# GELU outputs split into two 16-bit parts ahead of the transpose, and transposed by DMA

## The edit

The clipped GELU output stays in the layout of tokens on partitions. ScalarE copies the whole 2048-column row to f16, VectorE subtracts that from the f32 row and writes the second f16 part, and the sync queue moves each part with a transposing DMA from SBUF to SBUF: eight transfers of 128 x 2048 f16. TensorE's transposes of h are gone, and the first block of a tile's projection waits for both transfers. The scaling is done in place, so it waits for `square`. The orders on ScalarE, VectorE and the sync queue are changed with it; `finish` of all tiles comes behind the last `low_h`.

```diff
-        hq = bs[:, 1:3, :]
+        pair = bs[:, 1:3, :].rearrange("p r f -> p (r f)").bitcast(F16).rearrange("p (r v f) -> p r v f", r=2, v=2)
...
-                for i in range(TILES):
+                def store(i):
                     for j, (_, cols) in enumerate(out_pieces(i)):
                         sp.wait_ge(res_done, i + j + 1)
                         sp.dma_start(out_t[:, i, cols], xo[:, i, cols]).then_inc(out_done, 16)
+
+                def turn(i):
+
+                    if i >= 2:
+                        sp.wait_ge(o_full, i - 1)
+                    sp.wait_ge(h_hi_ready, i + 1)
+                    sp.dma_start_transpose(hi[:, i % 2].rearrange("p (q t) -> p q t", t=P), pair[:, i % 2, 0]).then_inc(h_hi_in[i], 16)
+                    sp.wait_ge(h_lo_ready, i + 1)
+                    sp.dma_start_transpose(lo[:, i % 2].rearrange("p (q t) -> p q t", t=P), pair[:, i % 2, 1]).then_inc(h_lo_in[i], 16)
+
+                for i in range(TILES):
+                    turn(i)
+                for i in range(TILES):
+                    store(i)
...
                 def hi_x(i):
-                    t = t_of["x", i]
-                    act.wait_ge(t_full, t + 1)
-                    nc.scalar.activation(xhi[:, i], bank(t), ACT.Copy).then_inc(hi_done, 1)
-
-                def hi_h(i, k):
-                    t = t_of["h", i, k]
-                    act.wait_ge(t_full, t + 1)
-                    nc.scalar.activation(hi[:, i % 2, k * 512:(k + 1) * 512], bank(t), ACT.Copy).then_inc(hi_done, 1)
+                    act.wait_ge(t_full, i + 1)
+                    nc.scalar.activation(xhi[:, i], bank(i), ACT.Copy).then_inc(hi_done, 1)
+
+                def hi_h(i):
+                    act.wait_ge(hq_ready, i + 1)
+                    if i >= 2:
+                        act.wait_ge(h_hi_in[i - 2], 16)
+                    nc.scalar.activation(pair[:, i % 2, 0], hb[i], ACT.Copy).then_inc(h_hi_ready, 1)
...
-                centre(1)
+                square(0)
                 gelu(2, 0)
                 hi_x(3)
+                centre(1)
                 gelu(2, 1)
-                square(0)
                 gelu(2, 2)
                 gelu(2, 3)
+                hi_h(0)
+                gelu(3, 0)
+                square(1)
+                gelu(3, 1)
                 centre(2)
-                for k in range(NB):
-                    gelu(3, k)
-                    hi_h(0, k)
-                    if k == 1:
-                        signs_on_act(act, CG + 2, raw[CG + 2])
+                gelu(3, 2)
+                signs_on_act(act, CG + 2, raw[CG + 2])
+                gelu(3, 3)
+                hi_h(1)
                 centre(3)
-                square(1)
-                for i in range(1, TILES):
-                    for k in range(HT):
-                        hi_h(i, k)
-                        if i + 1 < TILES and k == 1:
-                            square(i + 1)
+                square(2)
+                square(3)
+                hi_h(2)
+                hi_h(3)
...
-                def free_bank(t):
-                    if t < IN_TB:
-                        before = t - 2
-                    elif t < IN_TB + HT:
-
-                        pe.wait_ge(gelu_done, (TILES - 1) * NB + t - IN_TB + 1)
-                        return
-                    else:
-                        before = t - HT
-                    if before >= 0:
-                        pe.wait_ge(hi_done, before + 1)
-                        pe.wait_ge(lo_done, before + 1)
-
                 def transpose_x(i):
-                    t = t_of["x", i]
-                    free_bank(t)
+                    if i >= 2:
+                        pe.wait_ge(hi_done, i - 1)
+                        pe.wait_ge(lo_done, i - 1)
...
-                def transpose_h(i, k):
-                    t = t_of["h", i, k]
-                    free_bank(t)
-                    pe.wait_ge(hq_ready, 2 * i + k // 2 + 1)
-                    for a in range(4):
-                        q = k * 4 + a
-                        m = nc.tensor.transpose(bank(t)[:, a * P:(a + 1) * P], hq[:, i % 2, q * P:(q + 1) * P], ident[:, :])
+                        m = nc.tensor.transpose(bank(i)[:, a * P:(a + 1) * P], xq[:, i, a * P:(a + 1) * P], ident[:, :])
                     m.then_inc(t_full, 1)
...
                 def project(i, k):
@@ -1023,8 +1018,9 @@
                         pe.wait_ge(gam_ready, 5)
                     if k == 0 and i >= 2:
                         pe.wait_ge(res_done, i - 1)
-                    pe.wait_ge(hi_done, t_of["h", i, k] + 1)
-                    pe.wait_ge(lo_done, t_of["h", i, k] + 1)
+                    if k == 0:
+                        pe.wait_ge(h_hi_in[i], 16)
+                        pe.wait_ge(h_lo_in[i], 16)
                     for acc, cols in out_pieces(i):
                         for v, part in enumerate((hi, lo)):
...
                 for k in range(NB):
                     z(3, k)
-                    transpose_h(0, k)
                 for i in range(TILES):
                     for k in range(HT):
                         project(i, k)
-                        if i + 1 < TILES:
-                            transpose_h(i + 1, k)
...
-                def quantise_h(i):
+                def absmax_h(i):
...
                     link(nc.vector.reciprocal(t[:, HK:HK + 1], t[:, HA:HA + 1]))
+
+                def quantise_h(i):
+
+                    dve.wait_ge(squared, i + 1)
+                    nc.vector.tensor_scalar(hb[i], hb[i], tiny[:, i, HK:HK + 1], QB, ALU.mult, ALU.min).then_inc(hq_ready, 1)
+
+                def low_h(i):
+                    dve.wait_ge(hq_ready, i + 1)
+                    dve.wait_ge(h_hi_ready, i + 1)
                     if i >= 2:
-
-                        dve.wait_ge(t_full, t_of["h", i - 2, HT - 1] + 1)
-                    for j in range(2):
-                        half = slice(j * HALF, (j + 1) * HALF)
-                        nc.vector.tensor_scalar(hq[:, i % 2, half], hb[i][:, half], t[:, HK:HK + 1], QB,
-                                                ALU.mult, ALU.min).then_inc(hq_ready, 1)
-
-                def low_part(t, hi_part, lo_part):
-
-                    dve.wait_ge(hi_done, t + 1)
-                    nc.vector.scalar_tensor_tensor(lo_part, bank(t), -QB, hi_part, ALU.max, ALU.subtract).then_inc(lo_done, 1)
+                        dve.wait_ge(h_lo_in[i - 2], 16)
+                    nc.vector.scalar_tensor_tensor(pair[:, i % 2, 1], hb[i], -QB, pair[:, i % 2, 0],
+                                                   ALU.max, ALU.subtract).then_inc(h_lo_ready, 1)
 
                 def low_x(i):
-                    low_part(t_of["x", i], xhi[:, i], xlo[:, i])
-
-                def low_h(i, k):
-                    low_part(t_of["h", i, k], hi[:, i % 2, k * 512:(k + 1) * 512], lo[:, i % 2, k * 512:(k + 1) * 512])
+
+                    dve.wait_ge(hi_done, i + 1)
+                    nc.vector.scalar_tensor_tensor(xlo[:, i], bank(i), -QB, xhi[:, i], ALU.max, ALU.subtract).then_inc(lo_done, 1)
...
                 quantise_x(3)
+                absmax_h(0)
+                low_x(3)
                 quantise_h(0)
-                low_x(3)
                 signs_on_dve(dve, CG + 1, raw[CG + 1])
+                absmax_h(1)
+                low_h(0)
+                signs_on_dve(dve, CG + 3, raw[CG + 3])
                 quantise_h(1)
-                low_h(0, 0)
-                low_h(0, 1)
-                signs_on_dve(dve, CG + 3, raw[CG + 3])
-                low_h(0, 2)
-                low_h(0, 3)
+                absmax_h(2)
+                low_h(1)
                 quantise_h(2)
-                for i in range(1, TILES):
-                    for k in range(HT):
-                        low_h(i, k)
-                    if i == 1:
-                        quantise_h(3)
-                    finish(i - 1)
-                finish(TILES - 1)
+                absmax_h(3)
+                quantise_h(3)
+                low_h(2)
+                low_h(3)
+                for i in range(TILES):
+                    finish(i)
```

More of the change, by code:

```diff
@@ L338, in build @@
         hq_ready = sem("hq_ready")
+        h_hi_ready = sem("h_hi_ready")
+        h_lo_ready = sem("h_lo_ready")
+        h_hi_in = [sem(f"h_hi_in{i}") for i in range(NT)]
+        h_lo_in = [sem(f"h_lo_in{i}") for i in range(NT)]
         t_full = sem("t_full")
@@ L357, in build @@
         RX, QX, SX, RH, SH, HSCR, HMAX2 = 14, 15, 16, 17, 18, 19, 23
-        transposed = [("x", i) for i in range(TILES)] + [("h", i, k) for i in range(TILES) for k in range(HT)]
-        t_of = {what: n for n, what in enumerate(transposed)}
-        IN_TB = TILES + HT
         OUT_CUT = D // 2
         def bank(t):
-            return tb[:, t % 2] if t < IN_TB else zb[:, (t - IN_TB) % HT]
+            return tb[:, t % 2]
         def out_pieces(i):
@@ L977, in z @@
                     if k == 0:
```

(30 more changed lines are left out.)

## What the kernel has to compute

```python
x = x + attn(layernorm(x))       # a selective scan, 16 states, ahead of the change
x = x + ffn(layernorm(x))        # the part that the change touches

def bitlinear(x, w):             # x: tokens x channels
    xn = (x - mean(x)) / sqrt(var(x) + 1e-6)
    gamma = max(abs(xn))         # over each token's row
    x_hat = clip(xn * 128 / gamma, -128 + 1e-6, 128 - 1e-6) * gamma / 128
    return x_hat @ ternarize(w).T            # w of -g, 0 or g

def ffn(x):
    h = gelu(bitlinear(x, w_fc))             # 512 -> 2048
    return bitlinear(h, w_proj)              # 2048 -> 512
```

## Baseline

| | |
|---|---|
| median of 3 runs | 265.45 us (265.36 to 274.66) |
| profiled execution, its own time | 264.97 us |
| its span, slowest core (all 8: 261.7 to 263.2) | 263.2 us |
| mean granted TensorE clock of that core | 0.987 |
| TensorE matmuls busy | 226.8 us, 86% |
| VectorE busy | 234.2 us, 89% |
| ScalarE busy | 193.7 us, 74% |
| GpSimd busy | 173.5 us, 66% |
| TensorE busy between 225 and 255 us of the span | 30.0 of 30 us |
| VectorE busy in the same 30 us | 21.1 us |
| ScalarE busy in the same 30 us | 17.4 us |

### Profiler output for the unedited kernel

The page is one execution under the profiler, slowest core; times in us unless marked ns, Lnnn a source line. Parts: engine busy times, 40 slices in busy tenths (PEclk is TensorE's granted clock), DMA queues, the critical chain, the costliest instruction groups (busy, mean ns, idle before and its releaser), DMA issues. The chain is left out here.

```text
span 263.2 us, 4528 instructions; the slowest of 8 cores (261.7 to 263.2 us)
## 1 busy us (share of the span) xinstructions
PE 226.8 (86%) x1560; PEld 175.3 (67%) x1560; DVE 234.2 (89%) x367; ACT 193.7 (74%) x312; POOL 173.5 (66%) x189
## 2 busy tenths in 40 slices
PE   5789699677995869779898898988999998899995
PEld 5538586467885769669687796975754444555574
DVE  3679999999999997999999999999999799879431
ACT  1159599798984669999897988989707899895210
POOL 4214999987969950599989999888387884040100
PEclk9999999999999959999999999999999999999999
DMA  7889500000000009999300000000000000000202
GB/s 166 258 296 292 164 0 9 0 0 1 2 1 0 2 0 228 291 296 326 139 0 4 0 2 0 0 2 1 4 0 0 0 2 1 0 0 0 82 13 69
DMA packets 4672, 17.47 MB, mean 66 GB/s; under 512 B 1237, under 2 KB 1493, under 8 KB 2986
## 3 DMA queue, kind: packets, MB, share of 16 engines
q1 hardware_dynamic: 4650, 17.18, 21.7%
HBM read 16.09 MB, written 1.09 MB: 65 GB/s over the span
## 5 line engine op out<-in xcount | busy, mean ns | idle before, releaser
L526 POOL TENSOR_TENSOR pp<-hh,cb 128x512 f32<-128x512 f32 (+1 forms) x62 | 73.6, 1217 | 21.1 <-DVE hh L1250 19.8
L635 ACT ACTIVATE w<-dsum,neg_a 128x512 f32<-128x512 f32 x64 | 42.2, 713 | 13.8 <-DVE w L1224 13.0
L901 PE MATMUL y<-ident,pp 128*128 128x128 f32 x256 | 42.0, 282 | 10.4 <-POOL pp L526 6.6
L635 ACT ACTIVATE w<-delta,neg_a 128x512 f32<-128x512 f32 x64 | 44.9, 713 | 7.2 <-DVE hh L1250 7.0
L874 PE MATMUL dbu<-dg,dut 128*128 128x128 f32 x256 | 35.5, 288 | 10.6 <-DVE w L1224 8.6
L1250 DVE TENSOR_TENSOR_SCAN hh<-w,hst,aux 128x512 f32<-128x512 f32 (+1 forms) x40 | 42.8, 1099 | 0.8 <-POOL pp L526 0.5
L874 PEld LDWEIGHTS dbu<-dg,dut 128*128 128x128 f32 x256 | 32.4, 200 | 14.2 <-issue 7.6
L901 PEld LDWEIGHTS y<-ident,pp 128*128 128x128 f32 x256 | 27.9, 141 | 20.2 <-POOL pp L526 17.7
L1250 DVE TENSOR_TENSOR_SCAN hh<-w,hst,dbu 128x512 f32<-128x512 f32 (+1 forms) x32 | 36.8, 1189 | 0.2 <-PE dbu L882 0.2
L874 PE MATMUL aux<-dg,dut 128*128 128x128 f32 x256 | 33.9, 281 | 1.3 <-DVE w L1224 1.3
L644 ACT ACTIVATE bs<-dut,bt 128x512 f32<-128x512 f32 x48 | 33.8, 709 | 0.0
(11 more groups left out here) (178 smaller groups left out, 403.2 us busy)
## 6 DMA issues: line engine op xcount, KB each, us to landing
cb<-in_w_pieces SPq DMA_DIRECT2D x4, 1024.0 KB, 10.0
cb<-c_dram SPq DMA_DIRECT2D x4, 1024.0 KB, 11.6
xl<-in_x_lead SPq DMA_DIRECT2D x4, 256.0 KB, 4.1
xo<-in_x_own SPq DMA_DIRECT2D x2, 512.0 KB, 8.8
hh<-b_dram SPq DMA_DIRECT2D x1, 1024.0 KB, 8.3
work_lead<-in_w_pieces SPq DMA_DIRECT2D x1, 1024.0 KB, 13.8
dsum<-in_w_pieces SPq DMA_DIRECT2D x1, 1024.0 KB, 16.9
xl<-in_w_pieces SPq DMA_DIRECT2D x1, 1024.0 KB, 19.1
```

What stands on the lines that cost most here:

```text
L526: nc.gpsimd.tensor_tensor(pp[:, r % 4, lo:hi], hh[:, r % 4, lo:hi], cb[:, n // per, n % per * CH + lo:n % per * CH + hi], ALU.mult).then_i ...
L635: nc.scalar.activation(da[:, g % DA], source, ACT.Exp, scale=neg_a[:, a, n:n + 1]).then_inc(exp_ready, 1)
L901: i = nc.tensor.matmul(y[:, t, a * P:(a + 1) * P], pp[:, r % 4, t * P:(t + 1) * P], ident[:, :], is_transpose=True, start=False, stop=(s = ...
```

## A guess before measuring

TensorE was taken to set the end, waiting for whole tiles to land. With 4 us transfers the end came near 263 us, with 5.8 us and the queue binding near 274 us; 272 us was forecast between them, range 265 to 292 us.

## On the chip

The kernel now needs 0.58% more time.

The changed kernel takes 267.06 us (median of 5, 266.83 to 267.55), the kernel before 265.73 us in the same comparison. The ratio is 1.0058 with a 95% interval of 1.0042 to 1.0074: slower by 1.3 us between the medians. The forecast had been 272 us, 6.5 us more than the 265.45 us known then. Now and then an execution runs in a slower state, one die at a lower clock (one of the five of the kernel before took 274.66 us); medians include such executions, ratios leave them out. The profiled execution took 267.55 us, with a span of 265.8 us.

The account below looks back on a forecast made before the run.

Parts of the forecast that it names:

- 5 to 7 us of transposes: TensorE: sixteen transpose groups of h, 7.0 us, go, twelve (5.3 us) behind 227.59 us; alone, the end comes 5 to 7 us earlier.
- the wait of the scaling of tile 2 for its sum of squares: VectorE's quantise_h(2) waits for square(2), ending near 236 us on ScalarE, so low_h(2) ends near 244 us.
- the long idle time ahead of the first projection: TensorE idles some microseconds ahead of project(0), but that start has slack.
- the choice of 272 us: Forecast for the whole kernel, put between the cases ending near 263 us and near 274 us.
- the case of 46 us of queue time: Transfers of 5.8 us: the queue binds for 46 us from 220.5 us, then 7.4 us; end near 274 us, 13 us later.
- The case of 4 us: Transfers of 4 us: project(2) starts at 248 us, two tiles of 6.9 us follow; end near 263 us, 2 us later.
- rows of plain 1024 KB transfers: Profile rows: 1024 KB lands in 11.6 us, 256 KB in 2.0 us, so 512 KB may need 4 to 5.8 us.
- The rival of a landing under 3 us: Strongest way to not slower: tile 2 in at 247 us, time about 265 us; within 2% had 0.35, faster 0.05.

## Looking back

### Why the prediction was wrong in size, and what set the time

**The main cause.** TensorE's transposes of h were really on the path: with three quarters of them cut from the kernel before, and nothing else changed, it took 262.06 instead of 265.56 us. What took their place cost about as much and a little more, so the kernel came out 1.3 us slower. A projection of a tile used to start on its first quarter; now it needs the whole row scaled, copied, subtracted and moved, and TensorE stood still for 5.4, 0.6 and 2.6 us ahead of tiles 0, 1 and 2, where it had run without a gap. On core 1 the account closes to within 0.5 us. The first layer ended 3.6 us earlier than before (223.2 against 226.8 us): 1.3 us are three transpose groups, and about as much is a wait of TensorE for the low part of an input tile, which the new order on VectorE puts ahead of a 4.8 us scaling, so that it is no gain of the transposing transfers. Then 13 transpose groups of 0.44 us behind it are gone (5.7 us), 8.6 us of waits are new, and matmuls at the lower clock add 1.4 + 1.7 us (8.43 against 7.07 us, 9.63 against 7.94 us): together 2.4 us later, and the last matmul ended 2.9 us later (263.1 against 260.2 us). That core is the slowest of its execution, and that execution (267.55 us) the slowest of five.

**What held tile 2, which sets the end.** Three gates stood one close behind the other. The low part landed at 247.2 us; finish(0), the VectorE instruction that reads the output bank, had been put behind the last low_h and freed the bank at 245.4 us; and project(1) itself ended at 244.7 us. Neither of the two single repairs that were run helped:

| finish(0) | transfers as changed | transfers left out | transfers, tile 2 earlier |
|---|---|---|---|
| behind the last low_h | 267.06 us | 267.23 us | 268.43 us |
| earlier | not run | 263.51 us | 265.29 us |

Without the transfers alone the time stayed: project(2) started 1.7 us earlier, counted from the end of the first layer, but behind 5.4 us of idle time its 32 matmuls and the next 8 took 9.35 to 10.19 us on all eight cores, where six of eight had taken 7.94 us. With finish(0) moved as well the time fell by 3.7 us. With tile 2's parts made earlier alone it rose, since finish(0) then came 2.9 us later and let project(2) start 1.0 us later than the transfer had; with finish(0) moved as well it was 265.29 us, level with the kernel before, and TensorE then stood still for 1.0 to 1.5 us at tile 3, on seven of eight cores for its transfer. What finish(0) alone would give with the transfers untouched was not run; the landing at 247.2 us speaks against a gain.

**Right: the direction, and that removed TensorE time counts.** The forecast was slower, and the measured ratio of 1.0058 is slower and clear of 1, but it lies within 2%, an outcome that had 0.35, and not slower by over 2%, which had 0.60. The prediction put 5 to 7 us of transposes on the path; the kernel before with three quarters of them cut showed 3.5 us, a little under three quarters of that, as 1.28 us went into a new wait for VectorE.

**Right: which tile sets the end, and its way there.** It said that the start of tile 2 sets the end, and named the wait of the scaling of tile 2 for its sum of squares on ScalarE. The estimate was 236 us for that sum and 244 us for the end of low_h(2); the trace has 234.9 and 242.6 us. VectorE idled 1.9 us in that wait. It also said that the long idle time ahead of the first projection has slack. With TensorE's gaps filled by dummy transposes the first projection ran at full clock, 7.07 instead of 8.43 us, and the second one only waited longer, 1.61 instead of 0.56 us.

**Wrong: the size of the transfer and of the queue.** The step that failed is the choice of 272 us, between a landing in 4 us (last output near 263 us, 2 us later than before) and one in 5.8 us with the queue as the bound (last output near 274 us, 13 us later). The transfers that the projections waited for landed in 4.3 to 4.5 us. Only the two of tile 3 took longer, 6.6 and 5.8 us, and TensorE did not wait for them. The queue was not the bound: the eight issues stood 2.1 to 6.3 us apart, and issues of 2.1 us apart overlapped, so the case of 46 us of queue time, eight landings end to end, did not exist. The case of 4 us was the one to forecast; the rest was weight given to rows of plain 1024 KB transfers from HBM and to a tail.

In the kernel before, the last output ended at 261.1 us:

```profile
260.57 0.48 DVE xo L1323
```

The terms of the 4 us case add up to 262.3 us (248, two tiles of 6.9 us, 0.5 us for the last output), 1.2 us over that and not 2. With the measured 242.6 us for the end of low_h(2) and 4.5 us for the landing they give 261.4 us, 0.4 us over; with the 1.7 us that a fall of TensorE's clock behind the wait at tile 2 cost on core 1 they give 263.1 us, and on the profiled core the last output ended at 263.6 us. That the 4 us case comes close to the measured 1.3 us is in part luck: the landing took 0.5 us longer, low_h(2) ended 1.4 us earlier, and the clock was not in it. The rival of a landing under 3 us wanted tile 2 in at 247 us and 265 us for the kernel. Tile 2 was in at 247.2 us even with 4.5 us, and the kernel took 267.06 us.

**Left out: the clock and two gates.** The prediction's sum has no term for TensorE's granted clock. Ahead of the first projection that costs nothing, as there is slack. It is not zero behind the wait at tile 2: the mean granted clock was 0.66 from 247.3 to 251.0 us on core 1, after 2.6 us of idle time, where the kernel before had 1.00 in the same stretch, and 40 matmuls took 9.63 instead of 7.94 us. Weight loads in the slow stretch stand 0.43 us apart, against 0.22 us for a matmul at full clock (8 in 1.73 us):

```profile
249.15 0.15 PEld L1028 LDWEIGHTS aux<-w,cb 128*128 128x128 f16 x1 [0.28 <-issue]
249.57 0.15 PEld L1028 LDWEIGHTS aux<-w,cb 128*128 128x128 f16 x1 [0.28 <-issue]
```

The Trainium skill, page "TensorE: Matmul & The Clock Gate", section "Part 1: The HAM clock gate", gives the array two levels, 1.2 and 2.4 GHz, the lower one after idle time. The trace agrees on the two levels, 0.43 and 0.22 us; of the idle time it shows that the same gap of 2.5 to 2.7 us was followed by a fall on two cores and by none on the other six. Filling the gaps brought the median to 266.55 us only, so the clock is the smaller part of the loss. It is what took the gain away when the transfers alone were left out. Neither of the other gates was in the sum: finish(0) behind low_h(3), and the reuse of the transposed tile, which showed as 1.2 us of waiting in the sync queue once the rest was faster.

**On the price of the transfer.** The moving part ran at about 210 GB/s, so 512 KB took some 2.5 us, and with issue and completion 4.5 us. This view of DMA covers 242.6 to 247.4 us of core 1, in slices of 0.12 us, with tile 2's low part from its issue to its landing:

```profile
GB/s 4 0 0 0 0 0 0 0 0 0 51 183 226 218 211 207 213 194 215 222 218 218 213 222 218 215 211 209 205 166 139 130 169 226 222 203 207 211 215 198
```

The first 1.2 us behind the issue at 242.67 us carry nothing, then about 215 GB/s follow for some 2.3 us; the second rise is the next tile's high part. The Trainium skill, page "Advanced Engine Details and Errata", section "X-Bar Transpose (TRN2)", expects 350 to 400 GB/s, about as fast as a plain DMA; by that 512 KB would move in 1.3 to 1.5 us, an estimate. Here the trace differs, with about 210 GB/s, and the measurement decides.

### What to carry to other kernels

When a step moves off the busiest engine onto a path through other engines and a queue, price not its busy time but how early the first piece of the result reaches the consumer: here 7 us of work was traded for whole-row waits of 8.6 us. Look at every gate of the consumer's next start, the buffers that it must find free included: here a second gate had opened only 1.8 us before the last one, so that removing the last one let the consumer start just 1.7 us earlier, and a lower clock behind the longer idle time took that back. An instruction of 0.74 us that frees a bank stood at the end of VectorE's list, and moving it up was worth 3 to 4 us once the other gate was gone.

### What the runs showed that was not expected

- A transposing transfer of 512 KB from SBUF to SBUF travels as 256-byte pieces: the packets under 512 bytes rose from 1237 to 17877, by 16640, and eight transfers of 2048 pieces make 16384. It moves at about 210 GB/s. It holds the issuing queue for 1.9 to 2.2 us in the first six, and for 2.5 and 3.6 us in the last two; this is the row of the first one in the changed kernel:

```profile
219.91 2.11 SPq L428 DMA_TRANSPOSE cb<-bs  x1
```

- A gap of 2.6 us lowered TensorE's clock on two of eight cores and left it on the other six, in the same kernel and the same execution; those two cores had the longest spans (265.8 and 265.2 us, the others 263.2 to 264.3 us). As the metric is the slowest of eight, a fall that two cores meet can set the time. In the profiled executions the 40 matmuls behind tile 2's wait met the lower clock on none of eight cores after 0.4 to 0.5 us of idle time (gaps filled), on five after 2.6 us (no transfers, finish(0) moved), on four after 2.9 to 3.8 us (tile 2 earlier) and on all eight after 5.4 us (no transfers).
- On VectorE the scaling of tile 0 took 4.79 us as two halves in the kernel before and 2.66 us as one row, at another moment, in the changed one; the later tiles took 1.42 and 1.28 us. Why tile 0 is slow was not tested.
